# Five convolution steps instead of ten behind the last softmax exponential, and other places for the loads of mixing weights and image blocks

## The chip, the cores and the metric

The kernel runs on the 8 cores of one Trainium2 chip. A core has TensorE (matrix products), VectorE, ScalarE and POOL (elementwise work), SP (which here only issues DMA transfers) and 16 DMA engines. Each engine works through its own queue in order and waits on semaphores for the others. The metric is the device time of one execution in microseconds (us), that of the slowest core; before the change the median of three runs is 886.74 us (886.65 to 889.81).

## The reference, cut to what matters

The input x is 16 images of 512 channels and 64 x 64 pixels, in float32. Two layers, each added to its input:

```
x = x + dynamic_conv(gn(x))            # layer 0
x = x + fourier_mix(gn(x))             # layer 1

dynamic_conv(x):                       # for each image
  key     = softmax(K_w . x + K_b)     # 49 maps over the 4096 pixels
  filters = x . key                    # 7 x 7 taps for each channel
  filters = conv0_w . filters + conv0_b
  filters = relu(layernorm(filters) * ln_w + ln_b)
  filters = conv1_w . filters + conv1_b
  return depthwise_conv_7x7(x, filters)

fourier_mix(x):                        # reads the first and last 64 channels
  f = fft2(x)                          # over the pixels
  out1, out2 = f[first 64] . weights1, f[last 64] . weights2
  return real(ifft2(concat(out1, 0, out2)))
```

gn is a normalisation by groups of 16 channels, without weights.

## The kernel before, in words

Four cores' worth of images are shared by pairs of cores: each core has four images and 64 of the channels that layer 1 mixes of all four, and the remaining channels that it computes of two of them. The depthwise convolution is cut into 64 steps of 16 channels of one image. A step loads its input (`load`, 315 KB) into one of the buffers `xs`, copies it shifted by one column to a second quarter of the partitions (`copy`, ScalarE, L330) and by two to the other half (`shift`, VectorE, L349, or `shift_by_act`, ScalarE, L357), adds the edges (`rims`, POOL, L302 and L307), spreads the filters into weights (`expand`, POOL, L321), multiplies (`products`, TensorE, L375, 32 products), evicts with the bias (`evacuate`, ScalarE, L341) into one of three stages, and stores (`store`, SP, L260 for a step whose output layer 1 reads, L263 for the rest). Buffer, stage and bank of a step come free by the semaphores `step_done`, `stored` and `evacuated`: the eviction of step n waits for the store of step n - 3.

The program has four parts, each closed by a barrier of all engines.

- `prepare` makes the filters of the four images. Its order is a table of slots: an image starts every 16 slots (the last at slot 48), and `PE_AT`, `DVE_AT`, `ACT_AT`, `POOL_AT`, `SP_AT` say which piece of an image stands in which slot behind its start; `LAST_AT` moves pieces of the last image forward. Image 3's exponential (`exp`) stands in slot 64. Behind it come the gather of the taps (L1122), fold (L1131), ScalarE's outputs of it (L780), the first dense layer (conv0, L1140), its statistics (L965, L967), the layer norm (`ln_mean`, `ln_var`, `ln_relu`, L971 to L1000), the second dense layer (conv1), its outputs (L800), POOL's `band_fill` (L709 to L726), SP's `band_out` (L658), which stores the filters of an image as a padded band, and `load_bands` (L278), which loads them for four steps at a time. `LAST_CONV_AT` says in which of these slots steps are done, `order_steps` which steps these are (0 to 16 are done in `prepare`), `plan_copies` how far copies, shifts and edges have got by a slot. SP's `image_in` loads the finished blocks of an image for layer 1 (`load_image`, L405, two halves of 512 KB in runs of 128 bytes, into slots of the buffer `xt`), `PAIR_AT` places the statistics of images 0 and 1.
- `forward` is the transform of the two pairs of images: rows (L1316, 16 groups, each copied out by ScalarE, L1281), columns (L1326, 11 groups, L1288), and the store of the spectrum (L1232). `PLACES` says behind which group a step is done; 18 are done here. For the second pair the statistics (L453), mean, variance and normalising (L496) come first, behind `shifts("pair", 1)`.
- `mix` multiplies by 33 slices of mixing weights of 2 MB. Five slots of `xt` hold them: slices 0 to 4 are preloaded, slice n + 5 is loaded by ScalarE when slice n is used. Slices 0 to 2 are preloaded in `prepare` by ScalarE (`next_image`), 3 and 4 in `forward` by SP. The last 29 steps are done here, spread over 14 of the 17 pairs of slices.
- `backward` transforms back and adds.

## Time and profile before

| | us |
|---|---|
| runs before | 886.65, 886.74, 889.81 |
| profiled execution | 887.58 |
| its span, slowest core (6) | 885.8 |
| `prepare` ends | 425.4 |
| `forward` ends | 547.9 |
| `mix` ends | about 853.7 |

The table's first three rows are times of whole executions; the profile is of the slowest core of one execution, and its clock starts with the first instruction. The ends of the parts are where the queues start again behind a barrier. Over the span TensorE is busy 70%, VectorE 46%, ScalarE 37%, POOL 32%, and the DMA engines move 184.48 MB. A row of a queue gives start, duration, engine, line and operation, what is written and read, how many, and in brackets how long the engine sat idle ahead of it and what ended that. [...]

### The profile page before, as it was taken

How to read it: one execution, taken by the hardware profiler on the slowest of the kernel's cores; microseconds unless marked ns; L12 is line 12 of the kernel's file. 1: busy time of each engine (PE TensorE's matmuls, PEld its weight loads, DVE VectorE, ACT ScalarE, POOL GpSimd, SP SyncE). 2: the span in 40 equal slices, each digit the busy share in tenths (PEclk: the TensorE clock that was granted, in tenths of full speed). 3: DMA queues.
4: the chain of work that ended last, by engine and by line, in shares of the span. 5: the costliest groups of instructions: out<-in, count | busy, mean ns of one | idle time of the engine just before them, and what ended most of it. 6: DMA issues, size and time to landing. Idle time of an engine off the chain costs nothing. (4 is left out here: it accounts for less than half of the span.)

```text
span 885.8 us, 22832 instructions; the slowest of 8 cores (858.1 to 885.8 us)
## 1 busy us (share of the span) xinstructions
PE 618.9 (70%) x10066; PEld 435.6 (49%) x10066; DVE 408.6 (46%) x778; ACT 326.6 (37%) x435; POOL 282.3 (32%) x429
## 2 busy tenths in 40 slices
PE   0388889599979995254489395677787667666745
PEld 0137738565865694142266183454444444445545
DVE  2688679358856840432451522333233233332226
ACT  0004532005412652424586565333353353333100
POOL 0001121102302322344696365335444464541000
PEclk9986676757666777556688676777676798889878
DMA  7872801922183466504667756999999999999659
GB/s 228 252 208 70 312 1 25 292 113 81 52 266 93 103 169 222 154 27 104 133 161 200 263 168 203 274 307 328 314 320 309 310 297 332 316 346 322 244 117 293
DMA packets 105306, 184.48 MB, mean 208 GB/s; under 512 B 48568, under 2 KB 66744, under 8 KB 102136
## 3 DMA queue, kind: packets, MB, share of 16 engines
q1 hardware_dynamic: 79288, 83.12, 35.1%
q10 hardware_dynamic: 25920, 99.91, 33.4%
q8 instruction: 79, 1.29, 0.6%
q14 instruction: 19, 0.16, 0.1%
HBM read 152.33 MB, written 30.68 MB: 207 GB/s over the span
## 5 line engine op out<-in xcount | busy, mean ns | idle before, releaser
L375 PE MATMUL conv_ps<-xs,ws 128*32 128x256 f32 x2048 | 170.0, 488 | 35.7 <-issue 15.4
L302 POOL TENSOR_TENSOR xs<-xs,edge_rows 128x448 f32<-128x448 f32 x64 | 61.8, 966 | 407.5 <-DVE xs L349 232.9
L349 DVE COPY xs<-xs 64x2496 f32<-64x2496 f32 x52 | 83.2, 1602 | 198.6 <-ACT xs L330 198.4
L330 ACT COPY xs<-xs 32x2512 f32<-32x2512 f32 x64 | 146.3, 2287 | 44.3 <-DMA xs<-in_x_steps 21.5
L375 PEld LDWEIGHTS conv_ps<-xs,ws 128*32 128x32 f32 x2048 | 75.9, 135 | 116.5 <-issue 75.1
L1554 PE MATMUL m_ps<-xt,xr 128*32 128x64 f32 x4224 | 85.1, 243 | 46.5 <-issue 45.2
L1554 PEld LDWEIGHTS m_ps<-xt,xr 128*32 128x32 f32 x4224 | 77.3, 125 | 58.4 <-issue 55.5
L321 POOL TENSOR_TENSOR ws<-bands,ch_mask 128x256 f32<-128x256 f32 x128 | 95.1, 764 | 16.6 <-DMA bands<-band 16.6
L849 DVE BATCH_NORM_STATS2 stats<-xt 128x6 f32<-128x512 f32 x128 | 78.1, 678 | 38.6 <-DMA xt<-in_x_pix 38.6
L1093 PE MATMUL z_ps<-xt,kws 32*64 32x512 f32 x1024 | 80.2, 775 | 6.6 <-DVE kws L886 6.6
L341 ACT ACTIVATE stage<-conv_ps,cbias 128x256 f32<-128x256 f32 x128 | 53.5, 470 | 67.1 <-PE conv_ps L375 66.1
L1122 PE MATMUL z_ps<-xt,z 128*64 128x128 f32 x1024 | 74.4, 321 | 0.6 <-ACT z L756 0.5
L942 DVE STREAM_TRANSPOSE xt<-xt 128x1024 f32<-128x1024 f32 x64 | 74.3, 1212 | 0.0
L1122 PEld LDWEIGHTS z_ps<-xt,z 128*64 128x64 f32 x1024 | 72.4, 167 | 1.0 <-ACT z L756 0.6
L1511 ACT COPY yk<-m_ps 128x512 f32<-128x512 f32 x33 | 19.3, 585 | 139.5 <-PE m_ps L1554 139.5
L1466 DVE COPY xr<-xk 64x256 f32<-64x256 f32 x66 | 28.9, 438 | 81.2 <-PE m_ps L1554 77.6
L307 POOL TENSOR_TENSOR xs<-xs,edge_sides 128x288 f32<-128x288 f32 x64 | 57.4, 896 | 0.0
L1093 PEld LDWEIGHTS z_ps<-xt,kws 32*64 32x64 f32 x1024 | 25.4, 170 | 46.6 <-issue 39.5
L296 POOL TENSOR_TENSOR edge_sides<-rim,edge_mask 128x288 f32<-128x288 f32 x64 | 45.1, 704 | 0.0
L293 POOL TENSOR_TENSOR edge_rows<-rim,edge_mask 128x16 f32<-128x16 f32 x64 | 20.4, 318 | 73.3 <-DVE rim L923 66.2
L1583 PE MATMUL c_ps<-yt,gw 128*128 128x512 f32 (+1 forms) x34 | 24.5, 809 | 26.1 <-DVE yt L1484 26.1
L1476 DVE COPY yc<-u_ps 128x256 f32<-128x256 f32 (+1 forms) x34 | 18.9, 605 | 43.5 <-PE u_ps L1566 43.3
(138 smaller groups left out, 655.2 us busy)
## 6 DMA issues: line engine op xcount, KB each, us to landing
xt<-in_wts ACTq DMA_DIRECT2D x31, 2048.0 KB, 16.2
xt<-in_x_pix ACTq DMA_DIRECT2D x11, 2048.0 KB, 14.6
xs<-in_x_steps SPq DMA_DIRECT2D x64, 315.0 KB, 7.3
y_rest<-stage SPq DMA_DIRECT2D x48, 256.0 KB, 8.4
xt<-in_x_pix SPq DMA_DIRECT2D x5, 2048.0 KB, 16.9
bands<-band SPq DMA_DIRECT2D x16, 512.0 KB, 7.5
spec<-xh SPq DMA_DIRECT2D x2, 2112.0 KB, 12.0
y_blk<-stage SPq DMA_DIRECT2D x16, 256.0 KB, 3.8
```

The costliest lines, as they stand in the source:

```text
L302: self.nc.gpsimd.tensor_tensor(rows, rows, self.edge_rows[:].unsqueeze(3).broadcast_to([P, PAIRQ, 2, WO - 4]), ALU.add).then_inc(self.rimm ...
L307: self.nc.gpsimd.tensor_tensor(sides, sides, self.edge_sides[:].rearrange("p (m a b) -> p m a b", a=2, b=2), ALU.add).then_inc(self.rimmed, 1)
L321: self.nc.gpsimd.tensor_tensor(dst[:, o], wins[:, o].unsqueeze(2).broadcast_to(shape), self.ch_mask[:].unsqueeze(1).unsqueeze(3).broadcast ...
L330: self.nc.scalar.copy(self.xs[X_AT[n]][QP:2 * QP, :, 0:ERUN - 1], self.xs[X_AT[n]][0:QP, :, 1:ERUN]).then_inc(self.copied, 1)
L341: self.nc.scalar.activation(self.stage[:, n % ST, part], self.ps[n % 2][:, part], ACT.Identity, bias=self.cbias[:, img, pair // PAIRQ, hal ...
L349: self.nc.vector.tensor_copy(self.xs[X_AT[n]][2 * QP:4 * QP, :, 0:ERUN - 3], self.xs[X_AT[n]][0:2 * QP, :, 2:ERUN - 1]).then_inc(self.shif ...
L375: ins = self.nc.tensor.matmul(self.ps[n % 2][QP * q:QP * (q + 1), part], lhs, rhs, start=s == 0, stop=s == 1)
L849: done(v.bn_stats(stats[:, q % 2, c, 2 * h:2 * h + 2].rearrange("p e t -> p (e t)"), x[:, slot_of(b, q), c, h].rearrange("p i n -> p (i n)")))
L942: v.transpose(block, block).then_inc(s_turn, 1)
L1093: ins = mm(z_ps[TK * h:TK * h + TK, a], kws[part, QCG * q + c, :], x[part, slot_of(b, q), c, h].rearrange("p i n -> p (i n)"), start=q == ...
L1122: ins = mm(taps_ps[TK * h:TK * h + TK, P * q:P * (q + 1)], z[:, k, TK * h:TK * (h + 1)], x[:, slot_of(b, q), :, h, k, :], start=k == 0, st ...
L1554: ins = mm(m_ps[kx % 2][QP * q:QP * (q + 1), FCH * m8:FCH * (m8 + 1)], xr[:, kx % 2, m, :], wk[kx % WRING][:, s, m], start=s == 0, stop=s ...
```

## The change

`LAST_CONV_AT` has five slots behind image 3's exponential instead of ten: `prepare` does steps 0 to 11 instead of 0 to 16. `LAST_COPY_AT` names the slots in which copies run ahead there; all copies and shifts of `prepare` are now ScalarE's, and VectorE's first shift stands in `forward`. `forward` does 20 steps and begins with copies of the first ones; `mix` does 32. The statistics of images 0 and 1 stand five slots earlier. Images 2 and 3 are both loaded in `forward`, behind the store of their last step. Weight slices 0, 1 and 2 are loaded by SP in `forward`: 0 behind slice 3, 1 behind the first spectrum, 2 behind the steps of the second pair's statistics. `band_out` waits for each half of the band by itself.

```diff
@@ -91,8 +91,8 @@
 RIMMED = [_s + PERIOD + 1 for _s in START]
 CONV_AT = (7, 11, 13, 14)
 COPY_AT = (3, 6, 9, 12, 14)
-SHIFT_FROM = START[-1] + 23
-LAST_CONV_AT = (17, 23, 24, 25, 26, 27, 28, 29, 30, 31)
+LAST_COPY_AT = (18, 19, 21, 22)
+LAST_CONV_AT = (17, 24, 25, 26, 27)
 
 
 def order_steps():
@@ -138,8 +138,8 @@
 SP_AT = {37: ["band_out"], 38: ["bands_in"]}
 LAST_AT = {26: 25, 27: 26, 28: 26, 29: 27, 30: 27, 31: 27, 32: 28, 35: 28, 36: 29, 37: 30, 38: 31, 39: 32}
 DENSE_AT = 14
-PAIR_AT = START[-1] + 28
-IMAGE_AT = {START[-1] + 11: 0, START[-1] + 20: 1, START[-1] + 31: 2}
+PAIR_AT = START[-1] + 23
+IMAGE_AT = {START[-1] + 11: 0, START[-1] + 20: 1}
 UNITS = HW // P
 QTR = P // 4
 CG = C // QTR
@@ -148,7 +148,7 @@
 QCG = CG // T
 CHUNK = TURNS // T
 
-COPY_AHEAD, EXPAND_AHEAD, AHEAD = 2, 2, 3
+EXPAND_AHEAD, AHEAD = 2, 3
 
 
 def plan_copies():
@@ -157,16 +157,14 @@
     for s, n in enumerate(SLOT_STEP):
         if n is not None:
             copied, done = max(copied, n + 1), n
-        if s >= SHIFT_FROM:
-            copied = max(copied, done + COPY_AHEAD + 1)
-        elif s > PERIOD and s % PERIOD in COPY_AT:
+        if s - START[-1] in LAST_COPY_AT if s >= START[-1] + PERIOD else s > PERIOD and s % PERIOD in COPY_AT:
             copied = max(copied, min(copied + 1, done + XR + 1))
         plan.append(copied)
     return plan
 
 
 COPIED = plan_copies()
-ACT_SHIFTS = COPIED[SHIFT_FROM - 1]
+ACT_SHIFTS = COPIED[-1]
 
 
 def x_ring():
@@ -181,9 +179,9 @@
 
 
 
-PLACES = [("pair", 0), ("pair", 0), ("pair", 0), ("mean", 0), ("var", 0), ("rows", 0, 4), ("rows", 0, 11),
-          ("columns", 0, 1), ("columns", 0, 6), ("pair", 1), ("pair", 1), ("pair", 1), ("mean", 1), ("var", 1), ("rows", 1, 7),
-          ("columns", 1, 2), ("columns", 1, 7), ("after", 1)]
+PLACES = ([("rows", 0, 3), ("rows", 0, 7), ("rows", 0, 11), ("rows", 0, 15)]
+          + [("columns", 0, 2), ("columns", 0, 5), ("columns", 0, 8), ("columns", 0, 10)] + [("pair", 1)] * 5
+          + [("mean", 1), ("var", 1), ("rows", 1, 7), ("columns", 1, 2), ("columns", 1, 7), ("after", 1), ("after", 1)])
 FORWARD_STEPS = len(PLACES)
 
 HALFK = H // 2 + 1
@@ -651,10 +649,10 @@
             known, done = [-1], [-1]
 
             def band_out(b):
-                sp.wait_ge(p_band, TPAIRS * JW * (b + 1))
                 rows = P if b < OWN else BLOCK_PAIRS // TPAIRS + 1
                 dst = conv.band[b, 0:BROWS * PAIRN * WIN].rearrange("(r p t w) -> t p r w", r=BROWS, t=TPAIRS, w=WIN)
                 for t in range(TPAIRS):
+                    sp.wait_ge(p_band, TPAIRS * JW * b + JW * (t + 1))
                     sp.dma_start(dst[t, 0:rows], bandw[0:rows, t].rearrange("p j c u q -> p (j c) (u q)")
                                  ).then_inc(conv.band_stored, 16)
 
@@ -765,8 +763,6 @@
                 b_in, q_in = divmod(T * b + q + XSLOTS, T)
                 if b_in < IMGS:
                     load_x(act, b_in, q_in)
-                elif b == IMGS - 1 and q:
-                    spectral.load_weights(act, q - 1)
 
             def normalise(b):
                 act.wait_ge(pe_step["taps"], T * (b + 1))
@@ -809,8 +805,7 @@
 
             def both_copies(m):
                 conv.copy(act, m)
-                if m < ACT_SHIFTS:
-                    conv.shift_by_act(act, m)
+                conv.shift_by_act(act, m)
 
             for s, n in enumerate(SLOT_STEP):
                 if s == DENSE_AT:
@@ -825,7 +820,7 @@
                     conv.upto("copy", n, both_copies)
                     conv.evacuate(act, n)
                 conv.upto("copy", COPIED[s] - 1, both_copies)
-                if s == PAIR_AT + 4:
+                if s == PAIR_AT + 2:
                     pair.take_root(act, 0)
 
         @block.vector
@@ -1018,7 +1013,6 @@
                 pieces[f"half_turn{q}"] = lambda b, q=q: turn(b, q, half)
                 pieces[f"rest_turn{q}"] = lambda b, q=q: turn(b, q, rest)
 
-            conv.next["shift"] = ACT_SHIFTS
             for s in range(len(SLOT_STEP)):
                 if s == 4:
                     dve.wait_ge(heads_in, NHEAD)
@@ -1026,12 +1020,11 @@
                     dve.wait_ge(consts_in, NCONST)
                 for piece, b in pieces_at(s, DVE_AT, pieces):
                     piece(b)
-                conv.upto("shift", COPIED[s] - 1, lambda m: conv.shift(dve, m))
                 if s == PAIR_AT:
                     pair.stats(dve, spectral, 0)
+                if s == PAIR_AT + 1:
+                    pair.deviation(dve, pair_ps, 0)
                 if s == PAIR_AT + 2:
-                    pair.deviation(dve, pair_ps, 0)
-                if s == PAIR_AT + 4:
                     pair.variance(dve, pair_ps, 0)
             pair.normalise(dve, spectral, 0)
 
@@ -1171,7 +1164,7 @@
                     piece(b)
                 if s == PAIR_AT + 1:
                     pair.group_mean(pe, pair_ps, 0)
-                if s == PAIR_AT + 3:
+                if s == PAIR_AT + 2:
                     pair.group_var(pe, pair_ps, 0)
                 if n is not None:
                     conv.products(pe, n, 0)
@@ -1216,20 +1209,28 @@
                     conv.upto("load", n + XLATE, lambda m: conv.load(sp, m))
                     conv.store(sp, n)
                     conv.upto("bands", (n + 1) // GSTEPS + BR - 1, lambda g: conv.load_bands(sp, g))
-                    if n + 1 == BLOCK_DONE[-1]:
-                        spectral.load_image(sp, conv, IMGS - 1)
-
+                    for i in range(IMGS - 2, IMGS):
+                        if n + 1 == BLOCK_DONE[i]:
+                            spectral.load_image(sp, conv, i)
+
+            conv.upto("load", EARLY + XLATE - 1, lambda m: conv.load(sp, m))
             for b in range(PAIRS):
                 for place in ("pair", "mean", "var"):
                     steps(place, b)
+                if b:
+                    spectral.load_weights(sp, 2)
                 for i in range(NH):
                     steps("rows", b, i)
                 sp.wait_ge(h_done, NH * (b + 1))
                 spectral.load_weights(sp, T - 1 + b)
+                if b == 0:
+                    spectral.load_weights(sp, 0)
                 for i in range(NW):
                     steps("columns", b, i)
                 sp.wait_ge(xh_done, NW * (b + 1))
                 sp.dma_start(spec[b], xh[:]).then_inc(spec_out, 16)
+                if b == 0:
+                    spectral.load_weights(sp, 1)
                 steps("after", b)
             sp.wait_ge(spec_out, 16 * PAIRS)
 
@@ -1245,6 +1246,8 @@
                 for n in steps_at(*place):
                     conv.upto("shift", n + AHEAD, lambda m: conv.shift(dve, m))
 
+            conv.next["shift"] = ACT_SHIFTS
+            conv.upto("shift", EARLY + AHEAD - 1, lambda m: conv.shift(dve, m))
             for b in range(PAIRS):
                 shifts("pair", b)
                 if b:
@@ -1267,6 +1270,7 @@
                     conv.upto("copy", n + AHEAD, lambda m: conv.copy(act, m))
                     conv.evacuate(act, n)
 
+            conv.upto("copy", EARLY + AHEAD - 1, lambda m: conv.copy(act, m))
             for b in range(PAIRS):
                 steps("pair", b)
                 steps("mean", b)
```

VectorE before, from the eviction of image 2's bias (`cbias`) on: `fstat` and `fmv` are the filter's statistics, `ln_s` the layer norm's, `fil` the filter, `st` and `mv` the statistics of images 0 and 1.

```order
L1004 COPY cbias<-tail_ps 128x64
L965 BN_STATS fstat<-fil 128x6
L967 BN_AGGR fmv<-fstat 128x2
L349 COPY xs<-xs 64x8x312
L971 COPY ln_s<-tail_ps 128x1
L973 TENSOR_TENSOR ln_s<-fmv,ln_s 128x1
L975 TENSOR_TENSOR ln_s<-ln_s 128x1
L977 TENSOR_TENSOR ln_s<-ln_s,fmv 128x1
L349 COPY xs<-xs 64x8x312
L981 TENSOR_SCALAR ln_s<-tail_ps 128x1
L985 RECIPROCAL ln_s<-ln_s 128x1
L987 TENSOR_TENSOR ln_s<-ln_s 128x1
```

VectorE now, from behind the same `cbias` on:

```order
L451 BN_STATS st<-xt 128x6 x8
L454 BN_AGGR mv<-st 128x2 x4
L463 COPY mean<-head_ps 128x4
L465 TENSOR_TENSOR dev<-mv,mean 128x4
L467 TENSOR_TENSOR dev<-dev 128x4
L469 TENSOR_TENSOR dev<-dev,mv 128x4
L960 BN_STATS fstat<-fil 128x6
L962 BN_AGGR fmv<-fstat 128x2
L473 TENSOR_SCALAR var<-head_ps 128x4
L966 COPY ln_s<-tail_ps 128x1
L968 TENSOR_TENSOR ln_s<-fmv,ln_s 128x1
L970 TENSOR_TENSOR ln_s<-ln_s 128x1
```

The copies `xs<-xs` are gone from among the layer norm's instructions, and the statistics of images 0 and 1 stand ahead of the filter's.

SP's queue before in `forward`, from the load that stands ahead of the store of image 3's last step (`y_blk`); then image 3's load (`xt<-y_blk`), one slice of weights (`in_wts`), steps and the first spectrum (`spec`):

```order
L253 DMA xs1<-in_x_steps 32x2520
L260 DMA y_blk<-stage 128x2x256
L278 DMA bands<-band 128x1x1024
L405 DMA xt<-y_blk 64x64x32 x2
L398 DMA xt<-in_wts 128x4x1024
L253 DMA xs2<-in_x_steps 32x2520
L263 DMA y_rest<-stage 128x512
L253 DMA xs3<-in_x_steps 32x2520
L263 DMA y_rest<-stage 128x512
L1232 DMA spec<-xh 128x4224
```

SP's queue now, from the load of step 21 on, with the store of image 2's last step behind it:

```order
L251 DMA xs3<-in_x_steps 32x2520
L258 DMA y_blk<-stage 128x2x256
L276 DMA bands<-band 128x1x1024
L403 DMA xt<-y_blk 64x64x32 x2
L396 DMA xt<-in_wts 128x4x1024 x2
L251 DMA xs4<-in_x_steps 32x2520
L258 DMA y_blk<-stage 128x2x256
L251 DMA xs5<-in_x_steps 32x2520
L258 DMA y_blk<-stage 128x2x256
L251 DMA xs0<-in_x_steps 32x2520
L258 DMA y_blk<-stage 128x2x256
```

Image 2's load and two slices of weights now stand ahead of the stores of steps 16 to 19 and the loads of steps 22 to 25.

## Rows read from the trace of the kernel before

**Rows 1.** stretches: busy us (count) by engine, then clock, DMA share, GB/s

```profile
332.20:425.40 93.20, 41.22 (x374) 26.09 (x372) 28.26 (x50) 30.46 (x47) 34.27 (x58) 0.63 0.47 128
...
425.40:547.90 122.50, 86.54 (x1224) 60.39 (x1224) 45.10 (x45) 79.83 (x110) 81.05 (x114) 0.74 0.66 191
...
600.00:800.00 200.00, 142.85 (x3434) 91.72 (x3435) 66.10 (x94) 83.68 (x95) 92.16 (x124) 0.78 1.01 319
```

**Rows 2.** the waits of 332.2 to 425.4 us: total us, times, longest

```profile
DVE xs L349 <- ACT xs L330: 52.7, 6, 15.7
```

**Rows 3.** VectorE's queue, image 3: start, us, instruction [idle ahead]

```profile
359.06 1.45 DVE L349 COPY xs<-xs 64x2496 f32<-64x2496 f32 x1 [15.72 <-ACT xs L330]
...
362.39 0.53 DVE L977 TENSOR_TENSOR ln_s<-ln_s,fmv 128x1 f32<-128x1 f32 x1
...
370.46 1.45 DVE L349 COPY xs<-xs 64x2496 f32<-64x2496 f32 x1 [7.54 <-ACT xs L330]
...
376.18 0.26 DVE L1000 TENSOR_SCALAR fil<-fil 128x196 f32<-128x196 f32 x1
```

**Rows 4.** TensorE's queue in the same stretch

```profile
337.33 4.48 PE L1140 MATMUL tail_ps<-fil,c0w 128*128 128x49 f32 x32
...
343.98 0.43 PE L1145 MATMUL tail_ps<-fmv,all_avg 128*128 128x1 f32 x2
...
344.34 2.31 PE L375 MATMUL conv_ps<-xs,ws 128*32 128x256 f32 x32
...
376.59 7.04 PE L1140 MATMUL tail_ps<-fil,c1w 128*128 128x49 f32 x32 [7.19 <-DVE fil L1000]
```

**Rows 5.** ScalarE's queue in the same stretch

```profile
335.20 1.24 ACT L780 ACTIVATE fil<-tail_ps,shifts,rstds 128x49 f32<-128x49 f32 x4 [1.37 <-PE tail_ps L1131]
...
385.06 0.21 ACT L800 ACTIVATION_READ_ACCUMULATOR filw<-tail_ps,c1r,rstds 128x1 f32 x1
```

**Rows 6.** POOL's queue in the same stretch, band fill of image 3

```profile
394.30 1.24 POOL L720 COPY bandw<-filw 128x98 f32<-128x98 f32 x4
```

**Rows 7.** SP's DMA issues, image 1's load and the two band stores

```profile
317.77 5.63 SPq L405 DMA_DIRECT2D xt<-y_blk  x2
324.91 19.43 SPq L658 DMA_DIRECT2D band<-bandw  x2
...
403.03 4.56 SPq L658 DMA_DIRECT2D band<-bandw  x2
...
407.64 4.64 SPq L253 DMA_DIRECT2D xs<-in_x_steps  x1
```

**Rows 8.** SP's DMA issues in the forward stretch

```profile
466.52 6.96 SPq L405 DMA_DIRECT2D xt<-y_blk  x2
...
473.53 4.46 SPq L398 DMA_DIRECT2D xt<-in_wts  x1
...
478.04 0.50 SPq L253 DMA_DIRECT2D xs<-in_x_steps  x1
```

**Rows 9.** issues of 473 to 479 us: KB, landing us; all L405

```profile
xt<-in_wts SPq DMA_DIRECT2D x1, 2048.0 KB, 13.0
xt<-y_blk SPq DMA_DIRECT2D x1, 512.0 KB, 12.1
xs<-in_x_steps SPq DMA_DIRECT2D x1, 315.0 KB, 9.2
...
L405 SPq DMA_DIRECT2D xt<-y_blk x8: 580/2331/6306, 286.0 to 467.2; - x8
DMA to landing us min/median/max: 6.2/8.3/23.7
```

**Rows 10.** forward stretch: first copies, statistics of pair 1, its rows

```profile
425.37 4.47 ACT L330 COPY xs<-xs 32x2512 f32<-32x2512 f32 x2 [4.99 <-PEq L514]
...
494.23 4.84 DVE L453 BATCH_NORM_STATS2 st<-xt 128x6 f32<-128x512 f32 x8
...
509.04 6.11 PE L1316 MATMUL h_ps<-fh,xt 128*64 128x66 f32 x128 [2.55 <-DVE xt L496]
```

## The prediction

> **What bounds the kernel now.** I read the busy time by stretch first, then the waits and the five queues of the stretch behind the last exponential, then the queue of loads in the forward stretch. Three kinds of stretch stand out [rows 1]. From 332.2 to 425.4 us (93.2 us), where only image 3's filter is still in the making, no engine is busy for half of the time and the DMA engines stand at 0.47: this stretch is a chain of waits. The forward stretch, 425.4 to 547.9, has the DMA engines at 0.66. In the mix they are full, 1.01 between 600 and 800 us at 319 GB/s, so there a byte more is time more.
>
> In the first of these, VectorE waits 52.7 us in all for ScalarE's copies [rows 2]. Its queue shows what that holds up [rows 3]: the copy of step 12 (L349) starts at 359.06 after 15.72 us of idling, and the mean of image 3's layer norm, whose matmul was done by 344.4 [rows 4], stands behind it and ends at 362.92. The next copy idles 7.54 us and ends at 371.91; the rest of the layer norm follows and ends at 376.44. Each copy waits for ScalarE, which waits for a load that stood in the queue behind the band store of image 2, whose two issues took from 324.91 to 344.34 [rows 7] while ScalarE's queue was loading three mixing weights.
>
> **The tail, step by step.** What ends the same in both is ScalarE's L780, at 336.44 [rows 5]; nothing in front of it depends on what moved, but for the copies of steps 10 and 11, one and three slots earlier. The first now stands ahead of image 2's conv1 output and puts it some 4.6 us (a copy and a shift on ScalarE) later, and with it image 2's band fill; its bias matmul stands behind matmuls that end at 332.2, so the delay is covered, and I cost it at nothing (uncovered: up to 4.6 us). From 336.44, with durations of [rows 3 to 7]:
> conv0 4.48 -> 340.9; the group mean, a small matmul like L1145 (0.43) -> 341.3; step 8 (2.31) -> 343.7, and beside it four small VectorE instructions (2.4, as from 360.51 to 362.92), then two for the filter's statistics (1.2) -> 344.9; two small matmuls and step 9 -> 348.1; beside these the layer norm's mean, now with no copy ahead of it; the variance matmul and VectorE's 0.6 -> 349.2, step 10 on TensorE until 351; ScalarE's eviction of step 10 and root -> 352; the rest of the layer norm, 4.5 (371.91 to 376.44) -> 356.5; conv1, 4.48 or 7.04 by the two rows of a dense layer, between them 5.8 -> 362.3; ScalarE's four outputs 1.6 (383.63 to 385.27) -> 363.9; POOL's fill of the band 1.8 (four copies 1.24, two small ones ahead some 0.5) -> 365.7; the band store, whose issue took 4.56 and kept the load behind it issuing until 412.3, so 9.3 -> 375; the load of the bands -> 375.5. VectorE's normalising of images 0 and 1 is done before that. The stretch that ended at 425.4 ends at **375: 50 us less**. Bounds: conv1 at either row, 1.3 us each way, and the band store at its issue alone, 5 less: 46 to 56.
>
> Image 1 has to have landed when VectorE reaches its statistics, now ahead of the filter's, at 333. Its load was issued at 317.77 [rows 7]; the landings of such halves run from 6.2 to 23.7 us, median 8.3 [rows 9]. The 23.7 can only be one that shared the engines with the weights, which are gone from there; with the median it lands by 327.
>
> **The forward stretch.** It gets two steps more (20 for 18), three weights, image 2's load, and it begins without copies made ahead. I count from its start, us:
> three copies on ScalarE, 2.28 each (4.47 for two [rows 10]) -> 7, only then the first row of the transform; four rows and step 12 -> 12. A row costs some 0.7 us and a step 2.3 on TensorE, with a copy and an eviction on ScalarE between, about 5.5 for four rows and a step, an estimate -> 28.5 for step 15. ScalarE's copy 18 and its eviction, the store and its landing -> 34. Now the queue of SP decides, which holds one transfer behind another [rows 8]: image 3 was issued at 466.52, its second half at 467.2 landed 12.1 later at 479.3, the weight at 486.5 (473.53 and 13.0), the step's load at 487.2 (478.04 and 9.2) [rows 9]. So an image takes 8.9 (median) to 12.8, I take 11; the weight behind it 7.2, a further 2.1 MB at 319 GB/s 6.6, a step's load or store 0.7 to 0.9.
> Image 2 -> 45; weights 3 and 0 -> 58.8; load 22 and the store of step 16 -> 60.5. This store blocks: the stage has three buffers, so ScalarE's eviction of step 19 waits for it -> 61.4; the store of step 19 behind five transfers -> 66. Image 3, which waits for it -> 77; the spectrum of the first pair (2.1 MB) -> 83.6; weight 1 -> 90.2; loads 26 and 27 and a store -> 93. VectorE copies up to step 27 before it takes pair 1's statistics: eviction, copy, shift (4.6) -> 97.5. From there as before: from the statistics at 494.23 to the rows at 509.04, 14.8, and on to 547.9, 38.9 [rows 10] -> 151. Some overlap of stores and loads is likely; I take **150, 27 us more than 122.5**. Bounds: images at 8.9 and the weights never awaited by a step give 122.5 + 10 (two steps and the copies at the start); both images at 12.8 and the queue standing still between them give 165.
>
> A rule bears on the term that is largest here, the steps' transfers behind the weights. By the rows the load landed 0.7 us behind the weight, so it waited for all of it. The Trainium skill, "DMA: Bandwidth & Descriptors", section "Queues, rings and completion order", has it that one sequencer's rings are consumed in order, that a later transfer may still finish its write before an earlier one, and that an engine takes turns between two sequencers' rings. In order, the steps in this forward stretch wait for weights 0, 1 and 3, which ScalarE's rings would have moved beside them; the trace agrees with the first part in the 0.7 us, and no row of before shows one overtaking another.
>
> **The mix.** 32 steps for 29, each 0.32 MB of input, 0.26 of output and 0.13 of bands: 0.71 MB, at 319 GB/s 2.24 us, three of them **6.7 more**, with no room beside (share 1.01). The number of weights preloaded is five in both. Bounds 4 and 10.
>
> **Sum.** Against the profiled execution's 887.58 us: -50 + 27 + 6.7 = -16, so 871.3. The median of the runs shown, 886.74, is 0.8 below the profiled one; I say 871.
>
> **The rivals.**
> (a) The queue isn't on the path: images and weights go beside the rows, as the DMA share of 0.66 in before's forward stretch leaves room for 40 us. Then it grows by 10 only: 887.6 - 50 + 10 + 6.7 = 854. Against it stands the blocking store of step 16 behind two weights. 17%.
> (b) Slower: the queue of short runs. If each of the two images takes what the slowest half took, 23.7, the forward stretch grows by 2 x 13 more, to 176: 887.6 - 50 + 54 + 6.7 = 898. It turns slower when the forward stretch passes 166 (122.5 + 50 - 6.7). For it: the band store that needed 19.43 us to issue. Against: that was beside another queue's weights. 8%.
> (c) The tail doesn't shrink as said: image 1 is late, and its statistics now hold the filter's. At 341.5 (317.8 + 23.7) it adds 5.3 of statistics, the group mean and deviation behind it: some 7 us, 878. 10%.
> My own case 65%, by itself 862 to 880.
>
> **How the numbers follow.** A measurement of this kernel can tell 0.5% (4.4 us) from no change. Faster: my case, (a), and most of (c): 0.85. Within 0.5%: the upper end of my case and of (c): 0.08. Slower: (b), 0.07. The range takes in most of (a) and reaches to the upper end of (c): 855 to 884.
>
> **What would show it.** In the profile after: VectorE's layer norm of image 3 with no L349 copy among it and conv1's output some 21 us earlier; the forward stretch beginning near 375; an idle TensorE around its 40 to 60 us and 85 to 95 us, ended by ScalarE's eviction waiting for a store and by loads; VectorE's statistics of pair 1 behind a late copy of step 27; the mix starting near 525 and taking some 7 us longer. Wrong is the step on the tail if the forward stretch begins after 385; wrong is the step on the queue if pair 1's statistics start before 80 or after 115 us of the forward stretch.

## The result, and the profile after

The changed kernel takes 878.15 us (median of 15 runs, 871.15 to 885.93) against 886.58 us (15 runs, 882.52 to 894.31) for the kernel before on the same chip: a ratio of 0.9888, 95% interval 0.9860 to 0.9917, so it is 1.1% faster. Predicted were 871 us, a range of 855 to 884, and 0.85 on faster.

The profiled execution took 879.72 us. First the page's head of the kernel after, then its busy time by stretch on the slowest core, 2 (PE, PEld, DVE, ACT, POOL in us with counts; clock, DMA share, GB/s), the answer to [rows 1]:

```profile
span 877.9 us, 22832 instructions; the slowest of 8 cores (853.2 to 877.9 us)
```

```profile
317.70:362.60 44.90, 25.97 (x236) 20.65 (x230) 13.65 (x43) 9.24 (x28) 10.30 (x27) 0.68 0.27 68
362.60:520.00 157.40, 86.72 (x1288) 59.52 (x1288) 46.49 (x49) 90.01 (x119) 101.71 (x134) 0.76 0.75 204
600.00:800.00 200.00, 129.13 (x3378) 84.92 (x3374) 65.42 (x90) 84.68 (x95) 97.06 (x130) 0.85 0.98 303
```

The stretch in which only image 3's filter is made has fallen from 93.2 to 44.9 us, with the DMA engines down from 0.47 to 0.27. The forward stretch has grown from 122.5 to 157.4, though TensorE works there as long as before (86.5 and 86.7 us): what was added is waiting. The mix is still full, 0.98.

The slowest core is not the same in the two profiles (6 before, 2 after), and the cores of one execution differ by 25 us. So what follows compares **means over the eight cores** of a profiled execution, by four marks in each core's trace: the start of image 3's exponential (ScalarE's z from z_ps); the first POOL instruction of forward; SP's load of gw, with which the mix begins; SP's load of gh, with which the last stage begins. The tail runs from the first mark to the second. Each row is one execution, and its cores differ by up to some 10 us in a stretch (forward of the kernel after: 148.3 to 157.3), so a difference of a microsecond or two decides nothing.

| kernel | tail | forward | mix | sum | median us | ratio to before (95%) |
|---|---|---|---|---|---|---|
| before | 118.1 | 119.9 | 313.0 | 551.0 | 886.58 | |
| after | 66.7 | 153.0 | 320.9 | 540.6 | 878.15 | 0.9888 (0.9860-0.9917) |
| before_w_fwd | 106.8 | 131.5 | 310.1 | 548.4 | 881.10 | 0.9978 (0.9951-1.0006) |
| before_act_shift | 104.6 | 119.0 | 312.0 | 535.6 | 870.77 | 0.9824 (0.9769-0.9879) |
| ten_steps | 92.5 | 131.8 | 308.6 | 532.9 | 875.02 | 0.9888 (0.9840-0.9935) |
| ten_late | 92.4 | 124.3 | 310.8 | 527.5 | 863.20 | 0.9770 (0.9725-0.9815) |
| w_act | 67.8 | 142.1 | 319.3 | 529.2 | 864.07 | 0.9791 (0.9767-0.9815) |
| w_prepare | 67.8 | 138.2 | 320.8 | 526.8 | 861.69 | 0.9772 (0.9732-0.9812) |
| pair3 | 66.8 | 138.7 | 319.4 | 524.9 | 859.84 | 0.9765 (0.9725-0.9805) |
| copy_ahead | 66.9 | 145.2 | 318.0 | 530.1 | 868.91 | 0.9800 (0.9752-0.9849) |
| wp_pair3 | 68.3 | 132.5 | 317.7 | 518.5 | 858.62 | 0.9682 (0.9634-0.9730) |
| wp_pair3_copy | 72.3 | 126.4 | 318.9 | 517.6 | 855.03 | 0.9674 (0.9602-0.9746) |
| w_act_pair3_copy | 66.4 | 136.0 | 318.9 | 521.3 | 860.33 | 0.9693 (0.9633-0.9753) |
| w_late | 68.0 | 127.8 | 318.4 | 514.2 | 849.24 | 0.9612 (0.9565-0.9658) |

The kernel before ran beside each group of experiments and its median there was 882.5, 889.4, 884.1 and 884.4 us; each ratio is to the runs of its own chip, so the ratios are to be compared and not the medians. Against before, the change took 51.4 us from the tail, and gave back 33.1 in forward and 7.9 in the mix: -10.4 us of 875, beside the measured -1.1%. In the profile of the kernel before cores 4 to 7 show a lower granted clock (0.74 to 0.76) than cores 0 to 3 (0.82 to 0.83, means over the span), and on cores 0 to 3 alone the three differences are 50.7, 35.1 and 8.6, so they do not rest on that clock.

**The tail.** VectorE's queue of the kernel after (start, us, instruction, idle ahead and what ended it), the answer to [rows 3]:

```profile
321.15 4.83 DVE L451 BATCH_NORM_STATS2 st<-xt 128x6 f32<-128x512 f32 x8
...
335.02 0.15 DVE L966 COPY ln_s<-tail_ps 128x1 f32<-128x1 f32 x1
...
340.13 0.16 DVE L980 RECIPROCAL ln_s<-ln_s 128x1 f32<-128x1 f32 x1 [2.85 <-ACT ln_s L788]
...
342.19 0.26 DVE L995 TENSOR_SCALAR fil<-fil 128x196 f32<-128x196 f32 x1
```

SP's DMA issues in the same stretch, the answer to [rows 7]:

```profile
318.57 2.44 SPq L656 DMA_DIRECT2D band<-bandw  x2
...
351.27 3.56 SPq L656 DMA_DIRECT2D band<-bandw  x2
361.41 0.54 SPq L276 DMA_DIRECT2D bands<-band  x1
```

No L347 copy stands in the layer norm any more, and it is over 18.7 us behind ScalarE's four outputs of the folded taps (322.48 + 1.24 to 342.45), where before it took 40. The band store of image 2 is issued in 2.44 us instead of 19.43. The tail now ends with the band store of image 3: 10.1 us from its issue to the load that waits for it.

**Forward.** SP's issues in the kernel after, the answer to [rows 8]:

```profile
393.58 5.65 SPq L403 DMA_DIRECT2D xt<-y_blk  x2
399.28 4.78 SPq L396 DMA_DIRECT2D xt<-in_wts  x2
404.11 0.50 SPq L251 DMA_DIRECT2D xs<-in_x_steps  x1
...
429.03 4.42 SPq L403 DMA_DIRECT2D xt<-y_blk  x2
433.51 3.45 SPq L1231 DMA_DIRECT2D spec<-xh  x1
437.00 0.44 SPq L396 DMA_DIRECT2D xt<-in_wts  x1
437.48 1.02 SPq L251 DMA_DIRECT2D xs<-in_x_steps  x1
```

ScalarE's queue there:

```profile
362.61 6.66 ACT L328 COPY xs<-xs 32x2512 f32<-32x2512 f32 x3 [12.62 <-PEq L512]
...
423.42 2.28 ACT L328 COPY xs<-xs 32x2512 f32<-32x2512 f32 x1 [16.20 <-DMA xs<-in_x_steps]
...
455.16 2.28 ACT L328 COPY xs<-xs 32x2512 f32<-32x2512 f32 x1 [19.07 <-DMA xs<-in_x_steps]
```

And what came of it on VectorE and then on TensorE, the answer to [rows 10]:

```profile
462.13 4.84 DVE L451 BATCH_NORM_STATS2 st<-xt 128x6 f32<-128x512 f32 x8
```

```profile
476.94 5.98 PE L1320 MATMUL h_ps<-fh,xt 128*64 128x66 f32 x128 [2.11 <-DVE xt L494]
```

Both stalls are in ScalarE's copies of an input whose load stands in SP's queue behind image and weights: step 22's (issued at 404.11, in at 423.4, behind image 2 and weights 3 and 0) and step 26's (issued at 437.48, in at 455.2, behind image 3, the spectrum and weight 1). Together they are 35.3 us of idle ScalarE. In forward's first 31 us the DMA engines have room, and around the second stall they have none (columns as in the stretches above):

```profile
362.60:393.60 31.00, 23.10 (x422) 16.73 (x426) 11.62 (x7) 26.12 (x35) 27.55 (x34) 0.80 0.45 115
...
429.00:455.20 26.20, 9.25 (x112) 4.24 (x103) 4.60 (x3) 7.03 (x9) 16.64 (x23) 0.70 1.01 252
```

### The profile page after: what moved, and what is told of

It is laid out like the page before. It is cut to its first block and busy times, and to the rows that moved or that the text cites. A ratio compares the mean times of both kernels' runs of the same rounds, so it can differ in the third digit from the quotient of the medians.

```text
span 877.9 us, 22832 instructions; the slowest of 8 cores (853.2 to 877.9 us)
## 1 busy us (share of the span) xinstructions
PE 568.9 (65%) x10066; PEld 402.4 (46%) x10066; DVE 400.4 (46%) x778; ACT 326.2 (37%) x435; POOL 290.7 (33%) x429
## 5 line engine op out<-in xcount | busy, mean ns | idle before, releaser
L373 PE MATMUL conv_ps<-xs,ws 128*32 128x256 f32 x2048 | 154.5, 448 | 48.6 <-ACT stage L339 17.9
L300 POOL TENSOR_TENSOR xs<-xs,edge_rows 128x448 f32<-128x448 f32 x64 | 65.8, 1028 | 348.3 <-DVE xs L347 207.2
L347 DVE COPY xs<-xs 64x2496 f32<-64x2496 f32 x52 | 79.3, 1526 | 192.3 <-ACT xs L328 192.1
L373 PEld LDWEIGHTS conv_ps<-xs,ws 128*32 128x32 f32 x2048 | 70.8, 125 | 122.5 <-issue 76.4
L319 POOL TENSOR_TENSOR ws<-bands,ch_mask 128x256 f32<-128x256 f32 x128 | 103.6, 833 | 49.1 <-DMA bands<-band 36.2
L1558 PE MATMUL m_ps<-xt,xr 128*32 128x64 f32 x4224 | 78.8, 232 | 56.2 <-issue 56.2
L1558 PEld LDWEIGHTS m_ps<-xt,xr 128*32 128x32 f32 x4224 | 71.9, 118 | 67.1 <-issue 64.6
L1086 PE MATMUL z_ps<-xt,kws 32*64 32x512 f32 x1024 | 73.7, 719 | 10.8 <-DVE kws L881 10.8
L1470 DVE COPY xr<-xk 64x256 f32<-64x256 f32 x66 | 28.1, 426 | 75.4 <-PE m_ps L1558 71.3
L1115 PE MATMUL z_ps<-xt,z 128*64 128x128 f32 x1024 | 61.3, 283 | 1.1 <-ACT z L754 1.0
L1115 PEld LDWEIGHTS z_ps<-xt,z 128*64 128x64 f32 x1024 | 59.4, 143 | 1.6 <-ACT z L754 1.2
L291 POOL TENSOR_TENSOR edge_rows<-rim,edge_mask 128x16 f32<-128x16 f32 x64 | 17.5, 273 | 77.8 <-DVE rim L918 66.8
```

The source lines that it names most:

```text
L300: self.nc.gpsimd.tensor_tensor(rows, rows, self.edge_rows[:].unsqueeze(3).broadcast_to([P, PAIRQ, 2, WO - 4]), ALU.add).then_inc(self.rimm ...
L319: self.nc.gpsimd.tensor_tensor(dst[:, o], wins[:, o].unsqueeze(2).broadcast_to(shape), self.ch_mask[:].unsqueeze(1).unsqueeze(3).broadcast ...
L347: self.nc.vector.tensor_copy(self.xs[X_AT[n]][2 * QP:4 * QP, :, 0:ERUN - 3], self.xs[X_AT[n]][0:2 * QP, :, 2:ERUN - 1]).then_inc(self.shif ...
L373: ins = self.nc.tensor.matmul(self.ps[n % 2][QP * q:QP * (q + 1), part], lhs, rhs, start=s == 0, stop=s == 1)
L1086: ins = mm(z_ps[TK * h:TK * h + TK, a], kws[part, QCG * q + c, :], x[part, slot_of(b, q), c, h].rearrange("p i n -> p (i n)"), start=q == ...
L1115: ins = mm(taps_ps[TK * h:TK * h + TK, P * q:P * (q + 1)], z[:, k, TK * h:TK * (h + 1)], x[:, slot_of(b, q), :, h, k, :], start=k == 0, st ...
```

## The experiments

### Where the tail's 51 us came from

**before_w_fwd**: the kernel before, with the weights alone moved.

```diff
-                elif b == IMGS - 1 and q:
-                    spectral.load_weights(act, q - 1)
+                if b:
+                    spectral.load_weights(sp, 2)      # ahead of pair 1's rows
+                if b == 0:
+                    spectral.load_weights(sp, 0)      # behind weight 3
+                if b == 0:
+                    spectral.load_weights(sp, 1)      # behind the first spectrum
```

> The kernel before (ten steps behind the last exponential, copies by VectorE), with only weights 0 to 2 moved into the forward stretch at the places they have in the kernel after. Theory (the ten steps and VectorE's blocked copies make the tail, the weights a part of it by the 19.4 us issue of image 2's band store): prepare's end 409.9 on the mean becomes 395 to 405; forward 119.9 becomes 132 to 142; the time 887 becomes 887 to 900. Rival R2 (the weights' traffic is most of the tail's 51 us): prepare's end falls below 385, forward as above, the time 865 to 878, about what the whole change gives.

The tail fell by 11.3 us, and forward grew by 11.6; the time is the same within its interval. The theory stands, the rival falls: the weights are a fifth of the 51, and moving them pays nothing. Forward came out just below the span expected, and so did the time (0.9978 of before, where 1.000 or more was expected).

**before_act_shift**: the kernel before, with the tail's shifts by ScalarE alone.

```diff
-ACT_SHIFTS = COPIED[SHIFT_FROM - 1]
+ACT_SHIFTS = COPIED[-1]
```

> The kernel before, ten steps kept, with the tail's shifts made by ScalarE behind each copy as in the kernel after, so that VectorE's queue holds no wait for copies. Tells how much of the tail's 51 us is VectorE's blocked queue alone. Theory of the prediction (image 3's layer norm waited some 18 us on VectorE behind the copies of steps 10 and later): the layer norm ends up to 20 us sooner, but ScalarE gets ten shifts of 2.3 us and still waits for the late loads ahead of conv0's and conv1's outputs; tail 118 becomes 105 to 115, the time 887 becomes 874 to 884. Rival (late loads hold ScalarE as they held VectorE, so who shifts is worth nothing): tail 116 to 122, time unchanged or up to 5 slower.

The tail fell by 13.5 us to 104.6, 0.4 below the span expected. This one line makes the kernel 1.8% faster, no less than the whole change. But the reason given for it holds in part only. SP's queue and VectorE's in this kernel (slowest core, 6):

```profile
315.47 21.54 SPq L658 DMA_DIRECT2D band<-bandw  x2
```

```profile
334.97 0.16 DVE L981 TENSOR_SCALAR ln_s<-tail_ps 128x1 f32<-128x1 f32 x1 [1.44 <-PE tail_ps L1149]
360.77 0.16 DVE L985 RECIPROCAL ln_s<-ln_s 128x1 f32<-128x1 f32 x1 [25.64 <-ACT ln_s L792]
```

From the filter's statistics on VectorE reaches the variance with stops of 1.44 us and less, and then waits 25.64 us for the root, which stands on ScalarE behind copies; the first of them waited 13.54 us for its load. From the start of the exponential the layer norm is over after 66.0 us (298.22 to 364.20), before after 69.1 (307.37 to 376.44): the block moved from VectorE to ScalarE and only 3 us of the gain are there. More came later: POOL had the band of image 3 filled at 383.88 and SP issued its store at 383.92, where before 7.5 us lay between (395.54 and 403.03, [rows 6, 7]).

**ten_steps**: both of these edits, ten steps kept.

> The kernel before, ten steps kept behind the last exponential, with the two other parts of the change: shifts of the tail by ScalarE, and weights 0 to 2 in forward. What separates it from the kernel after is the five steps (and the order of pair 0's norm with them). On the mean of the cores the tail was 118 in before, 107 with the weights moved alone (-11), 105 with the shifts moved alone (-13.5), 67 with all. Theory (the parts add up, and the five steps are worth the rest): tail 92 to 97, forward 129 to 134, mix 310 to 313, the time 862 to 870. Rival (weights and shifts removed one and the same wait, behind image 2's band store): tail 102 to 106, so that the five steps are worth 36 to 40, the time 872 to 882.

The tail is 92.5: -25.6, for 24.8 as the sum of the two. So the two parts add up, and the rival falls; the root's wait is halved, as the loads of the copies ahead of it no longer stand behind a 21 us band store. What is left of it are copies and shifts of ScalarE's own, which wait for no load (336.12 to 346.21). VectorE on the slowest core, 2:

```profile
347.74 0.16 DVE L983 RECIPROCAL ln_s<-ln_s 128x1 f32<-128x1 f32 x1 [12.12 <-ACT ln_s L790]
```

The time expected (862 to 870) was missed: 875.02, although the stages' sum is 18 us below before's. The time is that of the slowest core, which in the profiled execution lay 14.6 us over the mean (873.6 and 859.0; before 885.8 and 875.1). What is left to the kernel after is five steps fewer, with what moved beside them: the order of forward's steps, image 2's load, and the place of the statistics of images 0 and 1. Together these take 25.8 us from the tail and put 21.2 into forward and 12.3 into the mix: a loss of 7.7 by the stages, no difference in the two ratios (both 0.9888). By neither reading are they a gain as the change places them.

### Where forward's 33 us came from

**w_prepare**: the kernel after, with weights 0 to 2 back behind the gathers.

```diff
+                elif b == IMGS - 1 and q:
+                    spectral.load_weights(act, q - 1)
-                if b:
-                    spectral.load_weights(sp, 2)
-                if b == 0:
-                    spectral.load_weights(sp, 0)
-                if b == 0:
-                    spectral.load_weights(sp, 1)
```

> The kernel after, but mixing weights 0 to 2 are loaded as in the kernel before, by ScalarE's queue behind the last gathers, in the stretch behind the last exponential. Theory: forward loses three weights from SP's queue, 153 becomes 130 to 138; the tail grows, since the band stores and the loads of image 1 and of the steps stand beside 6 MB again, prepare's end 358.6 becomes 360 to 370; in all 862 to 872. Rival R2 (most of the tail's 51 us came from the weights' absence, not from five steps fewer): prepare ends 20 us later or more, at 379 or beyond, and the time is 878 or above.

Forward fell by 14.8, the tail grew by 1.1. SP's issues and ScalarE's stalls on its slowest core, 3:

```profile
321.17 19.87 SPq L656 DMA_DIRECT2D band<-bandw  x2
```

```profile
420.93 2.28 ACT L328 COPY xs<-xs 32x2512 f32<-32x2512 f32 x1 [7.95 <-DMA xs<-in_x_steps]
...
446.79 2.28 ACT L328 COPY xs<-xs 32x2512 f32<-32x2512 f32 x1 [13.18 <-DMA xs<-in_x_steps]
```

The two stalls are 21.1 instead of 35.3 us, 14.1 less, nearly all of forward's gain: a weight ahead of each. The band store of image 2 takes 19.87 us to issue again, as before, and on the mean the tail grows by one microsecond only. It does so unevenly: seven cores stay between 65.6 and 69.1 us, and core 6 takes 75.7, as VectorE waits there for image 1:

```profile
329.47 4.84 DVE L451 BATCH_NORM_STATS2 st<-xt 128x6 f32<-128x512 f32 x8 [12.46 <-DMA xt<-y_blk]
```

With five steps ScalarE has no copy ahead of the layer norm's root any more, so late loads of the steps no longer hold the root; that this is what spares the other seven cores is read from the queues and not tested alone. The weights' move, worth 11 us to the tail with ten steps, was worth 1 with five, and cost 15.

**w_act**: the weights by ScalarE's queue at the start of forward, SP's three calls removed.

```diff
+            for kx in range(3):
+                spectral.load_weights(act, kx)
             conv.upto("copy", EARLY + AHEAD - 1, lambda m: conv.copy(act, m))
```

> The kernel after, but mixing weights 0 to 2 are issued by ScalarE's queue at the very start of the forward stretch instead of by SP between the steps' transfers. Theory (SP's one queue, in which images and weights stand ahead of the steps' loads and stores, sets the forward stretch): the two waits of ScalarE for inputs of 16.2 and 19.1 us shrink by a weight each (6.6 us), the first steps get some 0 to 5 us slower from the 6 MB moved beside them; forward 153 on the mean of the cores becomes 138 to 146, the time 878 becomes 863 to 871. Rival R1 (the added forward time is two steps and the start's copies, the queue is not on the path): forward stays at 151 to 155 and the time at 878. Rival R3 (the DMA engines themselves are what is short, not the order in the queue): forward also stays, since the bytes are the same, and steps 12 to 15 are later by what steps 22 and 26 gain.

Forward 142.1, in the span expected; rivals R1 and R3 fall, since the same bytes in the same stretch cost 10.9 us less. But the run changes the queue and the time together: the weights now move in forward's first 35 us, where the DMA engines stand at 0.99 (369.5 to 404.4) instead of 0.45. What the other queue is worth without the earlier time isn't shown. ScalarE on the slowest core, 6:

```profile
425.70 2.28 ACT L328 COPY xs<-xs 32x2512 f32<-32x2512 f32 x1 [9.56 <-DMA xs<-in_x_steps]
450.51 2.28 ACT L328 COPY xs<-xs 32x2512 f32<-32x2512 f32 x1 [12.14 <-DMA xs<-in_x_steps]
```

The stalls are 13.6 us shorter; image 2 was issued 34.8 us into forward (404.38 less 369.58) instead of 31.0, which gives 3.8 back. ScalarE spends 1.64 us issuing the weights ahead of its first copy, and from the issue of step 15's store to that of image 2 it is 4.7 us instead of 2.2. This is what the Trainium skill, "DMA: Bandwidth & Descriptors", section "Queues, rings and completion order", says in its terms: a ring is consumed in order, and an engine takes turns between rings; the runs agree with the first by the 13.6 us, and with the second by the 2.5 us that step 15's store took longer beside the weights.

**pair3**: two of the five steps moved from ahead of the statistics of pair 1 (the second pair) to behind them, and with them the two steps that stood between the statistics and the rows. Three steps ahead is what the kernel before had.

```diff
-[("pair", 1)] * 5
-          + [("mean", 1), ("var", 1), ("rows", 1, 7), ("columns", 1, 2), ("columns", 1, 7), ("after", 1), ("after", 1)])
+[("pair", 1)] * 3
+          + [("rows", 1, 3), ("rows", 1, 7), ("rows", 1, 11), ("rows", 1, 15)]
+          + [("columns", 1, 2), ("columns", 1, 5), ("columns", 1, 8), ("after", 1), ("after", 1)])
```

> The kernel after, with three of the five steps ahead of pair 1's statistics and the other two among its rows and columns (still 20 steps in forward), so that VectorE's copies stop at step 25 and the statistics no longer stand behind the loads of steps 26 and 27, which SP holds behind image 3, the spectrum and weight 1. Theory: the statistics start some 17 us sooner (at 80 to 86 us of forward instead of 99.5), the rows and columns of pair 1 take 6 to 12 longer with two more steps among them; forward 153 becomes 143 to 149, the time 868 to 874. Rival R1 (the queue is not on the path) and the view that the loads of 26 and 27 must be waited for wherever they stand: the rows start sooner but stop at step 26, forward stays at 151 to 155.

Forward 138.7, a little better than the 143 to 149 expected; with w_prepare's it is the largest gain of a single edit to the kernel after. VectorE, then TensorE, on the slowest core, 4 (forward from 365.1):

```profile
442.37 4.85 DVE L452 BATCH_NORM_STATS2 st<-xt 128x6 f32<-128x512 f32 x8 [6.35 <-DMA xt<-y_blk]
```

```profile
454.40 3.79 PE L1321 MATMUL h_ps<-fh,xt 128*64 128x66 f32 x64 [4.59 <-DVE xt L495]
```

The statistics start 77.3 us into forward instead of 99.5 and now wait for image 3 itself; the rows start at 89.3 instead of 114.3 and, with more steps among them, run 51.8 us to the mix instead of 43.0.

**copy_ahead**: three copies and shifts more on ScalarE in the tail, none at forward's start.

```diff
-LAST_COPY_AT = (18, 19, 21, 22)
+LAST_COPY_AT = (18, 19, 21, 22, 27, 29, 30)
```

> The kernel after with the copies and shifts of steps 12 to 14 by ScalarE in the tail, alone. Theory: step 15's store, and with it image 2 and all that stands behind it in SP's queue, comes 5 to 7 us sooner; forward 153 becomes 146 to 149, the tail stays, the time 878 becomes 870 to 874. Rival (the queue's transfers, not its start, set forward's end): forward 151 to 154, the time 876 to 880.

Forward 145.2 (-7.8; 146 to 149 expected), the tail the same: the rival falls, forward's end moves with its start, and ScalarE has that time in the tail.

### Together

**wp_pair3** (weights of w_prepare, places of pair3):

> Both edits that shortened forward, together: weights 0 to 2 behind the last gathers by ScalarE, and three steps ahead of pair 1's statistics. Alone each took 14 to 15 us from forward (153.0 became 138.2 and 138.7). If both worked on the same wait (the loads of 26 and 27 behind weight 1), the sum is smaller than its parts: weight 1 no longer delays the statistics, weight 0 still stands ahead of step 22's load and of image 3. Theory: forward 126 to 134, time 847 to 856. Rival (the two gains are separate waits and add up): forward 122 to 126, time 843 to 848. Rival (the 14 us are one and the same wait): forward 136 to 140, time 858 to 862.

Forward 132.5, in the span expected: 20.5 of the 29.1 that the two took apart. The time, 858.62 us, missed the 847 to 856. The weights' gain shrinks to 6.2, as weight 1 no longer stands ahead of the statistics.

**wp_pair3_copy** (with copy_ahead as well):

> As wp_pair3, and ScalarE makes the copies and shifts of steps 12 to 14 in the tail already (behind the layer norm's root and conv1's output), where it idles, instead of three copies at the start of forward. Theory: the first row of forward comes 7 us sooner and the tail stays at 67 to 69: 5 to 7 us less than wp_pair3, 842 to 850. Rival (the copies stand ahead of conv1's output on ScalarE, or image 2 then waits for step 15's load and store anyway): the tail grows by 2 to 5 us or the gain is lost at image 2, and the time is within 2 us of wp_pair3.

Forward fell 6.1 more and the tail grew by 4.0, within the rival's 2 to 5; the medians are 3.6 us apart and the ratios the same within their intervals. The rival comes nearer; 855.03 us missed the 842 to 850 expected.

**w_act_pair3_copy** (wp_pair3_copy with the weights by ScalarE at forward's start instead):

> The kernel after with weights 0 to 2 by ScalarE's queue at the start of forward, three steps ahead of pair 1's statistics, and the copies of steps 12 to 14 in the tail. Against the same with the weights in the tail (tail 72.3, forward 126.4): theory: the tail's growth came from the weights beside image 1's load and the bands, so the tail comes back to 67 to 69, while forward is 126 to 131, since 6 MB move beside the first steps and image 2; time 848 to 856. Rival (the tail grew by the copies ahead, not by the weights): tail 71 to 73, time 855 to 860.

The tail came back to 66.4, so it was the weights together with the copies that lengthened it. But forward is 136.0 and the time 860.33, both longer than expected: beside the first steps and image 2 the weights cost 10 us more than in the tail.

**w_late** (w_act_pair3_copy with the weights issued behind pair 1's root):

```diff
                     pair.take_root(act, b)
+                    for kx in range(3):
+                        spectral.load_weights(act, kx)
```

> As the run beside it (three steps ahead of pair 1's statistics, copies of steps 12 to 14 in the tail), but ScalarE issues weights 0 to 2 behind pair 1's root, some 80 to 85 us into forward, when images 2 and 3 are in. Theory (what counts in forward is what stands ahead of the two images; in the rows and columns of pair 1 there is room on the DMA engines): image 3 lands 6 to 12 us sooner, forward 118 to 124, tail 67 to 70, time 842 to 852. Rival (6 MB beside the steps' loads of pair 1 delays them and the first products of the mix as much): forward 126 to 131 or a mix that is 4 us or more longer, time 852 to 860.

849.24 us, ratio 0.9612: the best of all; its slowest run took 857.6 us, the fastest of before beside it 881.5. VectorE and the forward stretch on its slowest core, 6 (forward from 370.6):

```profile
434.04 4.84 DVE L452 BATCH_NORM_STATS2 st<-xt 128x6 f32<-128x512 f32 x8 [2.79 <-DMA xt<-y_blk]
```

```profile
370.60:499.10 128.50, 81.30 (x1288) 56.11 (x1288) 42.34 (x46) 82.51 (x115) 87.73 (x122) 0.83 0.87 253
```

Statistics at 63.4 us instead of 99.5, and 253 GB/s in forward for 204: the weights, issued at 441.72, now move in the rows and columns of pair 1, where the DMA engines stand at 1.00 (441.7 to 499.1). Against w_act_pair3_copy, the same queue at another time, forward is 8.2 us shorter. At 127.8 it missed the 118 to 124 expected and lies in the rival's 126 to 131, while the time lies in the theory's span: from the rows on it takes 53.1 us (446.06 to 499.1), so what was gained ahead of them is partly lost to the steps among them. The mix is no longer than in the other five-step kernels.

**ten_late**: before_act_shift with the weights at this late place.

> The kernel before with its ten steps and its order of the forward stretch; the tail's shifts by ScalarE, and weights 0 to 2 issued by ScalarE behind pair 1's root, late in forward. Tells whether five steps fewer behind the last exponential are worth anything once forward is ordered as well as in the best version (five steps, weights at the same late place: tail 68.0, forward 127.8, mix 318.4, mean span of the cores 839.5, time 849.2). Theory (a step taken out of the tail costs nearly as much in forward or the mix, unless forward has waits to fill): tail 92 to 95, forward 119 to 125, mix 308 to 313, mean span 845 to 853, time 858 to 867, so that five steps fewer are worth 6 to 14 us there. Rival (the five steps are worth nothing, all came from the shifts and the weights): mean span 837 to 843, time 847 to 854.

0.9770 against 0.9612, and 527.5 against 514.2 by the stages: once forward is ordered so that waits are filled, five steps fewer are worth 13 us, together with the order of forward, the copies ahead and image 2's place, in which the two kernels also differ. With ten_steps beside after they were worth nothing or less.

## Why the prediction was right, and where not

- **Tail, 50 us less.** Right: 51.4, and the chain came step by step. From the end of ScalarE's outputs of the folded taps it put the layer norm's end at 20, conv1's outputs at 27.5, the band's fill at 29.3, the end at 39; the trace has 18.7, 26.3, 28.1 and 38.9. Image 1 was in when VectorE reached its statistics (321.15, no wait), so rival (c) did not come about; on core 6 of w_prepare it did, with a tail of 75.7 us. Which part of the change does it was only told as one; the runs put 13.5 on ScalarE's shifts, 11.3 on the weights and the rest on the five steps with what moved beside them, and show that the weights' share all but vanishes once the five steps are gone.
- **Forward, 27 us more.** The mechanism was right in the main, the size too small: 33.1. On the slowest core, from forward's start: step 12 done at 12.5 (12 said), step 15 at 27.0 (28.5), image 2 issued at 31.0 (34), step 22's load in at 60.8 (60.5), image 3 issued at 66.4 (66), step 26's in at 92.6 (93), statistics at 99.5 (97.5), the rows at 114.3 (112.3). The first stall ended otherwise than said: not the store of step 16 held ScalarE's eviction of step 19, but the load of step 22 held the copy ahead of it for 16.20 us, and the eviction (425.72) followed the copy at once. The term that failed is the last, "and on to 547.9, 38.9": it took 43.0 (476.94 to 519.95). The new order has two steps behind the last column where the old had one, and a step there is a copy and an eviction on ScalarE, some 3.1 us that nothing covers (from the last column on 12.0 us, before 9.2); the sum did not count it. With it the prediction's 151 becomes 154, and on this core 157.3 was measured.
- **Rival (a), the queue is not on the path**, falls: forward grew by 33.1 and not by 10, and w_act and w_prepare took 10.9 and 14.8 us out of it by moving nothing but weights out of that queue, to an earlier time or out of forward.
- **Rival (b), short runs**, did not come: forward stayed below 166 on every core (148.3 to 157.3).
- **Mix, 6.7 more**: 7.9, within its bounds of 4 to 10. At the 303 GB/s of the window above instead of 319, three steps of 0.71 MB would be 7.0.
- **The sum.** -16 was said, -10.4 came: 6 of it is forward, 1 the mix, and the tail gave 1 more. The predicted 871 was too low by about that; 878.15 was measured.
- What the prediction didn't weigh is that the weights need not have moved. Its own sum has 6.6 us for a weight in SP's queue, and the bound for their absence from the tail was never worked out.

## What to carry to other kernels

A load that is moved to relieve one stage is to be priced in the stage that it lands in, behind the queue that it lands in: here three weights saved the tail 1 us and cost forward 15, and the same loads by another engine's queue, issued when the last urgent transfer is in, cost forward 1.4 (127.8 against 126.4 with them in the tail). A step that is taken off one stage's chain comes back in the next unless it fills a wait there; look for what an in-order engine must do ahead of the instruction that the next stage needs, as VectorE's copies ahead of the statistics, worth 14 us. A part of a change that wins beside one neighbour can be worth nothing beside another, so try each part alone and the whole without it.

## What the runs showed of the hardware

The issue of image 2's two band stores took SP 2.4 to 2.5 us on every core of the nine kernels that have no weights in ScalarE's queue at that time (after 2.44 on core 2), and 13.3 to 25.9 us on every core of the five that have them (before 14.2 to 25.9, before_act_shift 16.2 to 24.7, w_prepare 13.9 to 20.6, wp_pair3 13.3 to 18.7, wp_pair3_copy 13.9 to 22.4): five to ten times as long. How little it costs where nobody waits behind it was as new to me as its size: in w_prepare seven of eight tails took 65.6 to 69.1 us, for 65.6 to 68.4 in the kernel after. Why the issue is held isn't settled by these runs. The weights share the DMA engines with image 1's load, which stands ahead of the stores in SP's own queue and came late in some of the same executions (VectorE waited 12.46 us for it on core 6 of w_prepare, 16.76 on core 4 of wp_pair3), so the cause can lie in either queue.
